# A limit of two on the way for the indirect transfers of the expert slots

**Trace summary.** The page is one execution under the profiler, slowest core; times in us unless marked ns, Lnnn a source line. Parts: engine busy times, 40 slices in busy tenths (PEclk is TensorE's granted clock), DMA queues, the critical chain, the costliest instruction groups (busy, mean ns, idle before and its releaser), DMA issues.

```text
span 526.9 us, 14330 instructions
## 1 busy us (share of the span) xinstructions
PE 468.9 (89%) x4121; PEld 330.4 (63%) x4121; DVE 416.6 (79%) x1519; ACT 358.0 (68%) x782; POOL 286.2 (54%) x579
## 2 busy tenths in 40 slices
PE   3898999999999999999999999989787789999981
PEld 1644646656545555555565556459677689998971
DVE  6888888998998999899898898875656555557865
ACT  7476777767767876876877858875546457776750
POOL 5513454454666766666667665725555555545532
PEclk9859999999999999999999999999999899999997
DMA  7324233133233233233233325812122222225553
GB/s 226 127 85 132 70 101 105 52 105 100 71 110 114 73 102 115 79 100 111 85 99 117 92 81 172 232 46 64 52 71 78 82 67 74 70 83 176 178 171 101
DMA packets 49453, 54.92 MB, mean 104 GB/s; under 512 B 6563, under 2 KB 41553, under 8 KB 49376
## 3 DMA queue, kind: packets, MB, share of 16 engines
q1 hardware_dynamic: 44736, 45.18, 29.6%
q0 software_dynamic: 4320, 8.47, 4.8%
q10 hardware_dynamic: 320, 0.36, 0.2%
HBM read 34.96 MB, written 17.90 MB: 100 GB/s over the span
## 4 chain that ended last, share of the span: by engine, by line
PE 54%; DVE 26%; ACT 6%; issue 6%; another core or an unknown queue 4%; DMA 3%; POOL 1%; ACTq 1%; POOLq 0%; SPq 0%; DVEq 0%
PE psO L1046 11%; DVE psS L1360 9%; PE psS L1009 8%; PE psT L1208 7%; DVE maxs L1363 6%; PE psM L1219 5%; PE psO L1219 5%; PE psT L1022 4%; PE psS L1208 2%; ACT PT L822 2%; PE psS L1198 2%; PE psS L1012 1%; DVE xn L1289 1%; DVE maxs L1360 1%
## 5 line engine op out<-in xcount | busy, mean ns | idle before, releaser
L822 ACT ACTIVATE PT<-psT 128x512 f32<-128x512 f32 x320 | 172.4, 597 | 70.7 <-PE psO L1046 45.8
L1360 DVE CUSTOM_DVE_ANT_0 psS<-mask_row,psS 128x512 f32<-128x512 bf16 (+1 forms) x232 | 142.8, 624 | 27.5 <-PE psS L1009 27.3
L1009 PE MATMUL psS<-Ks,Qs 96*128 96x128 bf16 (+3 forms) x512 | 134.2, 310 | 11.4 <-DVE maxs L1363 6.4
L598 POOL TENSOR_SCALAR_AFFINE_SELECT PT<-PT 128x512 f32<-128x512 f32 x124 | 76.7, 633 | 70.2 <-ACT PT L822 68.4
L706 POOL DMA_INDIRECT token_y<-Qs,y_row x71 | 70.9, 998 | 75.9 <-DVE Qs L1761 41.8
L1022 PE MATMUL psT<-Qs,Ks 108*128 108x384 bf16 (+3 forms) x512 | 109.0, 299 | 2.8 <-ACT PT L822 2.1
L1009 PEld LDWEIGHTS psS<-Ks,Qs 96*128 96x128 bf16 x512 | 50.6, 99 | 56.3 <-DVE maxs L1363 25.4
L629 POOL DMA_INDIRECT sorted_x<-xn,place x64 | 63.2, 987 | 30.8 <-issue 11.3
L1363 DVE TENSOR_REDUCE maxs<-psS 128x2 f32<-128x512 f32 (+3 forms) x120 | 76.2, 671 | 3.3 <-PE psS L1012 2.6
L1046 PE MATMUL psO<-PT,Vs 128*32 128x512 f32 (+3 forms) x1024 | 75.8, 436 | 0.5 <-ACT PT L822 0.5
L1022 PEld LDWEIGHTS psT<-Qs,Ks 108*128 108x128 bf16 x512 | 44.0, 97 | 30.0 <-ACT PT L822 9.9
(11 more groups left out here) (260 smaller groups left out, 749.8 us busy)
## 6 DMA issues: line engine op xcount, KB each, us to landing
Qs<-q_parts SPq DMA_DIRECT2D x96, 96.0 KB
Ks<-k_parts SPq DMA_DIRECT2D x95, 96.0 KB
xs_t<-sorted_x SPq DMA_DIRECT2D x71, 65.0 KB
w_sb<-in_L_ffn_w SPq DMA_DIRECT2D x16, 256.0 KB
k_parts<-kparts SPq DMA_DIRECT2D x8, 384.0 KB, 3.2
q_parts<-qparts SPq DMA_DIRECT2D x8, 384.0 KB, 3.4
x_all<-in_L_attn_x SPq DMA_DIRECT2D x8, 256.0 KB, 4.9
v_all<-token_y SPq DMA_DIRECT2D x4, 512.0 KB
```

What stands on the lines that cost most here:

```text
L598: pool.affine_select(out=square, in_=square, compare_op=ALU.is_ge, fill=0.0, base=0, pattern=[[0, GH], [1, P]], channel_multiplier=-1).the ...
L822: act.activation(PT[:, n * T:(n + 1) * T], psT[:, bank, :], ACT.Exp).then_inc(prob_done[bank], 1)
L1009: last = pe.matmul(psS[:, bank, c0:c0 + n], Qs[0:QK_ROWS, g, h, j * P:n], Ks[0:QK_ROWS, g, h, 0:n], start=True, stop=alone)
L1360: dve.tensor_tensor_reduce(src, mask_row[:, (CH - 1 - j) * P:], src, 1.0, NEG, ALU.add, ALU.max, maxs[:, par, j, h:h + 1]).then_inc(scores ...
```

**Timings so far.**

- time, median of 3 runs: 509.28 us (507.67 to 510.44)
- profiled execution, span: 526.9 us
- PE busy: 468.9 us (89%)
- DVE busy: 416.6 us (79%)
- ACT busy: 358.0 us (68%)
- POOL busy: 286.2 us (54%)
- stores by POOL, line 706: 71, 70.9 us, 998 ns each; idle before them 75.9 us
- scatters by POOL, line 629: 64, 63.2 us, 987 ns each; idle before them 30.8 us
- slots, first to last store: 355.9 to 518.1 us

**Computes.**

```python
x = x + attention(layernorm(x))            # 16 heads, causal
n = layernorm(x).reshape(4096, 128)
probs = softmax(n @ gate_w.T)
topk_probs, topk_idx = top_k(probs, 2)
hidden = relu(einsum('th,ehf->tef', n, w1) + b1)
all_out = einsum('tef,efh->teh', hidden, w2) + b2
gathered = take_along_axis(all_out, topk_idx[:, :, None], axis=1)
x = x + sum(gathered * topk_probs[:, :, None], axis=1)
```

**Patch.** Ahead of each indirect transfer in the slots, store or scatter, POOL waits on a semaphore until the transfer two before it has landed. The order of the transfers is the same. Transfers ahead of the slots are not touched.

```diff
+            def scatters_behind(i):
+
+                return [(b, slots[i]) for b, slots in ((BATCH - 2, SCATTERS6), (BATCH - 1, SCATTERS)) if i in slots]
+
+            def two_on_the_way(i, scattering):
+
+                if scattering and not scatters_behind(i - 1):
+                    at_least(pool, y_scattered[(i - 1) % Y_RING], on_ring((i - 1) % Y_RING, i) * 16 if i else 0)
+                elif not scattering and scatters_behind(i - 1):
+                    pool.wait_ge(y_scattered[(i - 1) % Y_RING], on_ring((i - 1) % Y_RING, i) * 16)
+                else:
+                    for b, number in scatters_behind(i - 1 if scattering else i - 2):
+                        pool.wait_ge(scattered[1], ((b - KNOWN) * CH * TOPK + number + 1) * 16)
+                    if not scattering and not scatters_behind(i - 2) and i >= 2:
+                        pool.wait_ge(y_scattered[(i - 2) % Y_RING], on_ring((i - 2) % Y_RING, i - 1) * 16)
+
             def store_y(i):
 
+                two_on_the_way(i, False)
                 pool.wait_ge(y_copied, i + 1)
                 pool.indirect_dma_start(
...
             for i in range(NSLOTS):
                 store_y(i)
-                if i in SCATTERS6:
-                    scatter(BATCH - 2, SCATTERS6[i])
-                if i in SCATTERS:
-                    scatter(BATCH - 1, SCATTERS[i])
+                for b, number in scatters_behind(i):
+                    two_on_the_way(i, True)
+                    scatter(b, number)
```

**Estimate beforehand.** The chain PE, ACT, DVE of one slot was taken to bound the slots, with POOL beside it. Nothing removed and no binding waits summed to 0 us or some tenths: 509.5 us, range 506.0 to 513.5.

**Effect.** Change in run time: +3.4%.

The changed kernel takes 525.91 us (median of 4, 524.51 to 527.52) against 508.48 us (506.38 to 510.44): a ratio of 1.034, interval 1.030 to 1.038. It is 17.4 us slower.

A forecast was written before the change was run, and what follows sets the result against it.

The forecast's parts named there:

- A landing takes 2.10 us.: At the kernel's last store, the one landing the chain shows: started at 517.09, landed 2.10 us later.
- Two starts are 2.56 us apart, more than 2.10, so there is no wait.: Early slots: back-to-back starts are 1.26 to 1.30 us apart, two 2.56 us, longer than a landing; no wait.
- POOL makes up single slow landings in its idle time.: In the slots, POOL's idle time of 1.9 us and more was to absorb losses to single slow landings.
- landing under 3.7 us: Early slots: a pair has three transfers in 5.58 us; two in flight keep up if landing takes less than 3.7 us.
- Only two things could carry a delay on: the read behind the last scatter, and the last store.: First slot's read behind the last scatter (427.19); last store (517.09), needing that of 513.76, landed by about 515.9.
- The rival to slower: Landings of 4 us and more put early slots at POOL's pace: some 5 us, 515 us; chance of slower 0.23.
- In the late slots two starts are 3.8 us apart, no wait.: Late slots: a store starts every 1.90 us, two starts are 3.8 us apart, so no wait.
- Some tenths for the added waits.: Waits ahead of nearly every transfer in the slots: the sum was 0 us, or some tenths for them.

The follow-up runs named there:

- the second trace of the kernel before: The kernel before the change, run again with no edit for another trace: 509.73 us, its profiled execution spanning 507.9 us.

**Why the prediction was wrong.**

The prediction was no change, 509.5 us, on the ground that a transfer has landed before the one two behind it is ready to start, and that POOL has idle time to make up what it loses. The kernel became 17.4 us slower (ratio 1.034, 1.030 to 1.038). The main cause: with two on the way, POOL gets through the stores and scatters of slots 0 to 25 at 1.69 us each in place of 1.39, the last scatter starts 67.8 us after the first store in place of 55.7, and the block of sorted rows that slot 33 needs can't be read before it has landed, so that TensorE stands for 11.84 us where it didn't stand at all. With the limit on slots 0 to 25 alone the kernel took 523.96 us, with a wait of 12.06 us at the same block.

Point by point:

- "A landing takes 2.10 us." Wrong size, and the step that failed first. It was one row, the kernel's last store, when next to nothing else moves (the DMA engines' share is 0.02 from 517.1 to 519.2 us). Beside other traffic the changed kernel's trace shows 2.3 to 3.2 us in the last slots ahead of slot 26, and with the limit on slots 26 on alone a landing beside the result reads took 5.15 us. It isn't the limit that makes them long: nine stores of the slots in the second trace of the kernel before took 2.3 to 6.1 us, median 3.0. The Trainium skill, "DMA: Bandwidth & Descriptors", section "Anatomy of one DMA — SWDGE (gpsimd) path", gives about 2.0 us plus the bytes at 436 KB per us for one transfer on this path; the estimate for 64 KB is 2.15 us. By that the trace agrees for the quiet end (2.10) and lies above it in traffic. The Trainium skill, the same page, section "Latency and other measured facts", has the access time of device memory grow at high load and calls it the dominant part of the fixed cost; the direction agrees, and no run here separates it from a queue.
- "Two starts are 2.56 us apart, more than 2.10, so there is no wait." This left out a term: 0.76 us pass between a landing and the start of the transfer that waits for it (405.09 to 405.85). The trace of before had it too, 0.71 us of issue between DVE's add and the store that it released. Even the quiet landing then takes 2.10 + 0.76 = 2.86 us, more than 2.56. With the loaded landing of 2.78 us it is 3.5 us for two transfers.
- "POOL makes up single slow landings in its idle time." The idle time was read in an execution of 526.9 us, 18 us longer than the timed ones, in which ACT and DVE stalled and the early slots took 2.79 us each. Even there gaps of 0.7 to 1.8 us stand among those of 1.9 and more. In an execution of 507.9 us POOL has little to give between the first store and the last scatter: 55.7 us for 40 starts of which each fills some 1.28, so some 4.5 us of spare time in all, and from 392 us on hardly any (gaps of 0.30 to 0.5 us). The pace limit of "landing under 3.7 us" was worked out from the wrong slot time: at 1.39 us a transfer, two starts are 2.8 us apart, and with the restart of 0.76 us a landing has to stay under 2.0.
- "Only two things could carry a delay on: the read behind the last scatter, and the last store." The first was the right place. What failed was the size of the delay put on it.
- The rival to slower had the mechanism (early slots at POOL's pace) but priced it at 5 us, again from the slow execution's slots; it is 12 us of wait.
- "In the late slots two starts are 3.8 us apart, no wait." True for the quiet ones, wrong beside the result reads: limiting slots 26 on alone cost 6 to 7 us (514.63 us, ratio 1.012, 1.006 to 1.017), by way of SP, which stands at a result read until its stores have landed and issues the next block late. Counted from the first store, the block of the last slot but one was read 4.4 us later than without a limit, and PE, which waited 4.11 us for it, took it 4.5 us later. Together the two limits cost 17.4 us, alone 16.1 and 6.7; the spread of the executions leaves open whether one hides part of the other.
- The rest of the 16.3 us between first and last store beside PE's 11.84 us: after that wait, 11.84 us without a matmul, TensorE's granted clock was 0.50 of full speed from 427.3 to 431 us, the level of 1.2 GHz, and 1.00, the level of 2.4 GHz, from 435 us on; eight matmuls took 1.98 us where they take 1.06 before the wait. The first slot took 3.75 us (427.37 to 431.12), 1.6 more than the same one without the limit (2.14). The remaining 3 us fall in the slots behind it, where PE waits once more, 3.96 us, for the block of the last slot but one (0.38 us without the limit).
- "Some tenths for the added waits." Nothing measurable: with as many waits, each on a store four transfers back, the kernel took 508.10 us (ratio 1.002, 0.9995 to 1.005), three back 509.29 us (ratio 1.001, 0.998 to 1.004).

Not settled: with the last eight scatters moved ahead under the limit, so that the last stands behind the store of slot 21 in place of 25, PE's wait in its trace was 4.89 us in place of 11.84, while the kernel took 523.91 us (521.06 to 529.47), only 2.0 less than the changed kernel's 525.91. So the last scatter holds up that block, but how much time is gained by freeing it stays open. That POOL's lag then comes out as full buffers (DVE waited 7.4 us for them) rests on one long execution.

**What to carry to other kernels.**

A limit on transfers in flight sets a pace: the landing time under load plus the restart behind a wait, divided by the limit. Compare it with the engine's own pace in the stretch where its queue is longest, and follow the last transfer of that stretch to who waits for it. Before reading slack from a profile, compare its span with the timed runs: in an execution that is 3 to 4% too long, the idle time shown may be what made it long.

**What the runs showed of the hardware.**

- POOL issues indirect transfers of 128 rows of some 512 bytes every 1.27 to 1.30 us when nothing holds it; the row of 0.99 us in the profile isn't the transfer, which has landed 2.1 us after its start at the quiet end, 2.3 to 3.2 us on the chain of the early slots and up to 5.15 us (once 6.1, without a limit) beside reads of 512 KB. The Trainium skill, "Perfetto Trace Analysis", section "DMA Instruction — SWDGE (GPSIMD)", says of the profiled end of such an instruction that it marks the end of descriptor generation and not of the movement; the rows agree (0.99 against 2.09 in the last store).
- With the wait on a store three or four transfers back these landings cost nothing measurable, with two on the way 3.4%. At 1.39 us each, the pace of the early slots without a limit, three starts last 4.2 us, which covers 3.2 + 0.76 = 3.96; two last 2.8 us, which doesn't cover even the shortest, 2.10 + 0.76 = 2.86.
- The same kernel has been seen with a span of 526.9 us and of 507.9 us; the long one held stalls of 2 to 3.7 us in which ACT and DVE waited together, put down to an unknown queue. What they were stays open.
